# Four-layer GNN kernel on one core: the passes of the GCN layer joined in one stage with blocks opened together, and the edge product moved one visit ahead

## Chip, cores and metric

The kernel runs on one core of a Trainium2 chip. The metric is device time in microseconds (us) of one execution, and less is better. Of the engines, PE multiplies matrices (PEld is its weight load), DVE is the vector engine, ACT the scalar engine, POOL the general one, and SP only issues transfers and waits.

## Reference

3125 nodes carry 256 features each and 50000 edges, sorted by destination, carry 64. Four graph layers are applied, each as `x = layernorm(x + layer(x))`:

```python
# layer 0: three GCN passes (edges plus one loop per node)
h = relu(gcn(x, W1)); h = relu(gcn(h, W2)); out = gcn(h, W3)
#   gcn(h, W): h = h @ W.T; out = segment_sum(h[row] * dinv[row] * dinv[col], col) + b
# layer 1: one attention layer (softmax over the incoming edges of a node)
# layer 2: GIN with edge features
e = relu(edge_attr @ ee_w1 + ee_b1) @ ee_w2 + ee_b2
agg = segment_sum(x[src] + e, dst);  h = (1 + eps) * x + agg      # then an MLP 256-1024-1024-256
# layer 3: two attention layers
```

`deg` (edges into a node) gives `dinv = rsqrt(deg + 1)`.

## Kernel before

The 3125 nodes are 25 blocks (`NB`) of 125 (`P`). The program is a chain of stages, each one block of instructions per engine with a barrier of all engines behind it.

**Windows and edges.** `stage_edges` turns the edge list into dense matrices: for each block of destinations the counts of edges from every source (`a_dram`, 128 x 3125), a mask for the attention layers (`m_dram`), and per destination the sum of `relu(edge_attr @ ee_w1 + ee_b1)` with the degree in its last column (`e_dram`). A block has three sub-blocks of 42 destinations (75 in all). A sub-block takes the pairs of 128-edge tiles that its destinations touch: a *visit* handles one pair, 254 visits in all, of which 75 are the first of a sub-block. In a visit

- SP loads the pair's edge features (`ea`, two slots in turn); each load waits for the landing of the load before it,
- ACT makes their high half and a copy (`features`: `f_hilo`, `f_low`), DVE the low half (`low_features`, L402),
- PE multiplies them with the weights (the *edge product*, L529 and L530, into one bank `mlp`), and ACT applies the relu (L487),
- DVE marks sources and destinations of both tiles (`marks_of`, L424 and L425) and the destinations once more for the sum (L433),
- PE adds up the *counts* (L541, six matmuls) and the *sum* over edges (L547, two f32 matmuls, four records).

In a first visit PE also clears a bank (L536), and DVE and ACT copy out the sub-block before it (L410, L411, L477); in every third one DVE writes a block's mask (L395). POOL stores finished blocks. When all are stored, SP reads the degree column of `e_dram` into `k.deg` (L336), and the stage ends.

**GCN passes.** `stage_first_split` scales the node features and splits them in a high and a low half of 16 bits (`parts`), five groups of five blocks one after the other. `stage_aggregate` is then run three times, each a stage of its own, and a fourth time for the GIN layer behind `stage_norm_split`. It takes the 25 blocks in order; in step s

- DVE adds the loops to the diagonal of the block's counts, for the block after this one (`loops`, L918),
- PE sums: 25 matmuls of 512 columns (L845, the *sums* of block s), counts against `parts`,
- ACT and DVE put the halves together (`z`), find the largest entry, scale (L884 to L929, L888),
- PE transposes the block before (L856, *turn*), ACT and DVE split it again (L893, L946), and PE multiplies the one before that with the layer's weights (L866, *weigh*),
- DVE finishes it (L965) and writes the next pass's `parts` (L584, L586).

The counts come through a ring of five buffers, loaded by SP. A pass starts when DVE has split its weights (`own.split`) and added the first loops. In the second pass DVE also folds the projections of the later attention layers, behind its fifth step; SP loads them at that pass's start.

## Time and profile before

| | |
|---|---|
| time, median of 3 runs | 3200.91 us (3200.7 to 3204.31) |
| profiled execution: time | 3200.01 us |
| profiled execution: span | 3198.4 us, 53038 instructions |
| PE, DVE, ACT busy | 2784.9, 2420.8, 1483.1 us |
| edge stage, first to last sum | about 38 to 749 us |
| GCN: split and three passes | about 769 to 1300 us |
| GIN: split and pass | about 1699 to 1884 us |

Times in the rows below count from the start of the span. A row of the timeline gives start, length, engine, line, and in brackets how long the engine stood idle before it and what ended that. Records of matmuls that follow each other overlap by some 0.16 us, as their ends are modelled.

### The profile page before, as it was taken

The numbers are of one execution on the slowest core, as the hardware profiler recorded it, in microseconds if no ns is written. First come the engines' busy times: TensorE is split into PE (matmuls) and PEld (weight loads), VectorE is DVE, ScalarE is ACT, GpSimd is POOL, SyncE is SP. The second block draws the span as 40 slices with busy tenths as digits, with TensorE's granted clock in tenths as the row PEclk, the third lists the DMA queues.
The fourth block names the chain that finished last, engine by engine and source line by source line (L and its number), as shares of the span: only waits on it lengthen the run. The fifth ranks groups of instructions, "written<-read, shape, count | busy, mean of one in ns | idle before, by whom it ended". The sixth has DMA issues, their size and how long they took to land. (4 is left out here: it accounts for less than half of the span.)

```text
span 3198.4 us, 53038 instructions
## 1 busy us (share of the span) xinstructions
PE 2784.9 (87%) x14072; PEld 1926.0 (60%) x14073; DVE 2420.8 (76%) x5668; ACT 1483.1 (46%) x2967; POOL 92.7 (3%) x143
## 2 busy tenths in 40 slices
PE   4999999994998999688896979999976999879887
PEld 2544444442665656477784656767655777757775
DVE  5899999995555545789985757777767898588886
ACT  1455555553111111355562225666645665545556
POOL 0000011110000000000000001000000000000001
PEclk9999999997999999889998989999988999989999
DMA  2122334444333333433314521000014342233321
GB/s 70 50 90 92 112 112 132 131 138 147 131 117 118 127 111 110 140 111 117 95 40 147 179 80 28 0 0 0 0 44 138 122 128 73 85 118 121 121 61 41
DMA packets 194056, 302.13 MB, mean 94 GB/s; under 512 B 33372, under 2 KB 170607, under 8 KB 193942
## 3 DMA queue, kind: packets, MB, share of 16 engines
q1 hardware_dynamic: 181014, 251.11, 25.4%
q0 software_dynamic: 12928, 49.65, 4.4%
q8 instruction: 53, 0.87, 0.1%
q14 instruction: 61, 0.50, 0.0%
HBM read 252.71 MB, written 47.98 MB: 94 GB/s over the span
## 5 line engine op out<-in xcount | busy, mean ns | idle before, releaser
L1516 PE MATMUL ps<-h_att,t_p 125*125 125x257 f32 x3750 | 863.7, 389 | 96.3 <-DVE t_p L1463 66.0
L1516 PEld LDWEIGHTS ps<-h_att,t_p 125*125 125x125 f32 x3750 | 703.1, 191 | 249.2 <-DVE t_p L1463 109.7
L1342 ACT ACTIVATE t_e<-t_rrow,q 125x625 f32<-125x625 f32 x375 | 303.5, 809 | 277.4 <-DVE t_p L1463 274.4
L1452 DVE TENSOR_TENSOR t_e<-t_e 125x1250 f32<-125x1250 f32 (+1 forms) x195 | 274.1, 1406 | 70.5 <-ACT t_e L1344 69.1
L1463 DVE SCALAR_TENSOR_TENSOR t_p<-t_e,m_counts 125x625 f32<-125x625 f32 x375 | 298.9, 805 | 27.8 <-PE ps L1516 16.5
L845 PE MATMUL ps<-parts_a,a_ring 125*125 125x512 f16 x1250 | 281.9, 383 | 42.9 <-DVE a_ring L918 42.9
L487 ACT ACTIVATE r_e<-ps 125x512 f32<-125x512 f32 x254 | 152.0, 598 | 324.8 <-PE ps L530 324.8
L1344 ACT ACTIVATE t_e<-t_rrow,q_slope 125x625 f32<-125x625 f32 x375 | 300.2, 801 | 0.0
L425 DVE TENSOR_SCALAR marks<-t_iota,begin,key 125x1050 f16<-125x1050 uint16 x508 | 280.0, 551 | 0.1
L541 PE MATMUL ps<-marks,low_hot 125*128 125x504 f16 x1524 | 273.5, 313 | 0.0
L547 PE MATMUL ps<-r_e,dst_hot 125*42 125x257 f32 x1016 | 272.7, 391 | 0.0
L845 PEld LDWEIGHTS ps<-parts_a,a_ring 125*125 125x125 f16 x1250 | 170.8, 138 | 137.8 <-DVEq L690 43.7
L1377 DVE SCALAR_TENSOR_TENSOR m_qmax<-m_masks,q,m_qmax 125x625 f32<-125x625 bf16 x288 | 249.7, 867 | 3.7
L529 PE MATMUL ps<-w_hi_e,f_hilo 128*125 128x256 f16 x508 | 132.5, 285 | 78.5 <-DVE f_hilo L402 73.6
L541 PEld LDWEIGHTS ps<-marks,low_hot 125*128 125x128 f16 x1524 | 131.0, 98 | 97.3 <-issue 3.2
L529 PEld LDWEIGHTS ps<-w_hi_e,f_hilo 128*125 128x125 f16 x508 | 69.3, 136 | 192.2 <-issue 149.1
L424 DVE TENSOR_SCALAR low_hot<-lo_iota,low 125x128 f16<-125x128 f16 x508 | 129.1, 254 | 60.0 <-PE ps L541 37.2
L547 PEld LDWEIGHTS ps<-r_e,dst_hot 125*42 125x42 f32 x1016 | 100.4, 118 | 109.7 <-issue 60.3
L845 PE MATMUL ps<-parts_c,a_ring 125*125 125x512 f16 x625 | 140.7, 382 | 28.0 <-DVE a_ring L918 28.0
L1664 PE MATMUL ps<-mw_hi,m_ut_hi 128*125 128x512 f16 x400 | 154.1, 385 | 10.6 <-ACT m_ut_hi L1744 10.5
L884 ACT ACTIVATE g_z_lo<-ps 125x256 f32<-125x256 f32 x75 | 28.7, 383 | 287.6 <-PE ps L845 287.6
L845 PE MATMUL ps<-parts_b,a_ring 125*125 125x512 f16 x625 | 144.5, 390 | 12.8 <-DVE a_ring L918 12.8
(275 smaller groups left out, 4275.4 us busy)
## 6 DMA issues: line engine op xcount, KB each, us to landing
a_ring<-a_dram SPq DMA_DIRECT2D x100, 781.2 KB, 4.3
m_masks<-m_dram SPq DMA_DIRECT2D x75, 781.2 KB, 6.0
m_counts<-a_dram SPq DMA_DIRECT2D x75, 781.2 KB, 4.6
ea<-in_eaT SPq DMA_DIRECT2D x255, 125.0 KB, 2.1
a_dram<-a_out POOLq DMA_DIRECT2D x25, 781.2 KB, 3.9
m_dram<-m_out POOLq DMA_DIRECT2D x25, 781.2 KB, 3.9
gi_staged<-in_L_gnn_w SPq DMA_DIRECT2D x10, 512.0 KB, 6.0
xs<-in_x POOLq DMA_DIRECT2D x1, 3125.0 KB, 35.2
```

The costliest lines, as they stand in the source:

```text
L425: dve.tensor_scalar(marks[:, i], k.t_iota[:].rearrange("p c w -> p (c w)"), begin, key[:, tile[i]], ALU.add, ALU.is_equal).then_inc(s_mark ...
L529: pe.matmul(mlp[:, i], f_hilo[:, i, :], w_hi[:], start=True, stop=False, skip_group_check=True)
L541: mm = pe.matmul(k.ps[:, 3 * h + m, 0:(end - c) * W], low_hot[:, i, :], marks[:, i, c * W:end * W], start=(first and i == 0 and m < 2), st ...
L547: mm = pe.matmul(esum(h), dst_hot[:, i, :], r[:, i, :], start=False, stop=False, skip_group_check=True)
L845: mm = pe.matmul(k.ps[0:P, bank, :], a_ring[0:P, i, c * P:(c + 1) * P], parts[:, c, :], start=(c == 0), stop=(c == NB - 1))
L1342: act.activation(e[:, m, 0, c % 2, :], rrow[:, 0].rearrange("p j n -> p (j n)"), ACT.Exp, bias=k.q[:, c:c + 1])
L1344: act.activation(e[:, m, 1, c % 2, :], rrow[:, 1].rearrange("p j n -> p (j n)"), ACT.Exp, bias=k.q_slope[:, c:c + 1]).then_inc(s_e, 1)
L1377: dve.scalar_tensor_tensor(qmax[:], chunk(masks, c), k.q[:, c:c + 1], qmax[:], ALU.add, ALU.max).then_inc(s_max, 1)
L1452: dve.tensor_tensor(x, x, e[:, m, 1, 0:many, :], ALU.max).then_inc(s_x, 1)
L1463: dve.scalar_tensor_tensor(p[:, p_slot(g, c)], e[:, m, 0, c % 2, :].rearrange("p (j n) -> p j n", j=GB), 1.0, chunk(counts, c), ALU.min, A ...
L1516: mm = pe.matmul(k.ps[0:P, j, 0:D + 1], p[:, p_slot(g, c), j, :], k.h[:, c, :], start=(c == 0), stop=(c == NB - 1))
L1664: pe.matmul(ps_m[1][:, n, :], ut_hi[:, 0, c, :], part_w[:, c, n * 512:(n + 1) * 512], start=(c == 0 and part_w is w2_hi), stop=False, skip ...
```

## The change

1. In the edge stage the edge product of visit t+1 stands between the counts and the sum of visit t, in one of two banks in turn. ACT makes the features of t+1 ahead of the relu of t, and DVE writes both tiles' marks first and the low half of t+1 behind them. `ea` has four slots instead of two.
2. POOL fetches each block's degree column behind that block's stores, on its own queue; SP's one transfer at the end is gone.
3. The first split and the three GCN passes are one stage (as are the split before GIN and the GIN pass). At the start PE sums three blocks together, five columns of counts for each as every group of `parts` comes ready; at a later pass it sums two blocks together, between the last turns and weighings of the pass before. Loops are added three blocks ahead, and PE turns block s-1 behind the sums of s. Five banks hold sums instead of three. (`TAIL_A`, `TAIL_B` and `TAIL_C` are 18, 21 and 24.)
4. The projections are loaded by POOL at the start of the joined stage.

```diff
-        ea = sb("ea", [128, 2, 2 * P], F32)
+        ea = sb("ea", [128, 4, 2 * P], F32)
-                sp.dma_start(k.deg[:], k.e_dram[:, :, D].rearrange("b p -> p b")).then_inc(s_deg, 16)
+                        pool.dma_start(col(k.deg, b), rows[:, D:D + 1]).then_inc(s_deg, 16)
                         marks_of(0)
-                        low_features()
                         marks_of(1)
+                        low_features(1)
                         dve.wait_ge(s_acc, t + 1)
...
                     def visit(first):
+                        features(1)
                         t = act.snap(done)
                         act.wait_ge(s_acc, t + 1)
-                        act.wait_ge(s_mlp, t + 2)
-                        act.activation(r[:, :, 0:D], mlp[:], ACT.Relu).then_inc(s_r, 1)
+                        act.activation(r[:, :, 0:D], mlp(t), ACT.Relu).then_inc(s_r, 1)
                         act.reg_add(done, done, 1)
-                        features()
...
+                def edge_product(ahead):
+                    t = pe.snap(done)
+                    pe.wait_ge(s_fcopy, t + (5 + ahead))
+                    pe.wait_ge(s_flo, t + (5 + ahead))
+                    out = mlp(t + ahead)
...
                             mm.then_inc(s_used[i], 1)
+                        edge_product(1)
                         pe.wait_ge(s_hot, t + 1)
                         pe.wait_ge(s_r, t + 1)
...
+                def opening(n, together):
+                    given = prelude.s_lo if n == 0 else s_parts[n - 1]
+                    def piece_of(first, end):
+                        pe.wait_ge(given, end)
+                        for s in range(together):
+                            sums(n, s, s, first, end)
+                    if n == 0:
+                        for m in range(NG):
+                            piece_of(m * GB, (m + 1) * GB)
+                    else:
+                        piece_of(0, TAIL_A)
+                        turn(n - 1, NB - 1, GB - 1)
+                        weigh(n - 1, NB - 2, GB - 2)
+                        piece_of(TAIL_A, TAIL_B)
+                        weigh(n - 1, NB - 1, GB - 1)
+                        piece_of(TAIL_B, TAIL_C)                 # 24
+                        piece_of(TAIL_C, NB)
...
+                for m in range(NG + 1):
+                    prelude.dve_group(dve, k, passes[0][0], m)
+                    if m == 1:
+                        loops(0, 0)
+                        loops(0, 1)
+                        loops(0, 2)
+                owns[0].split(dve)
...
-            stage_first_split(nc, k, ring, pa, owns)
-            stage_aggregate(nc, k, "g1", ring, False, pa, "gcn", owns[0], out_parts=pb)
-            stage_aggregate(nc, k, "g2", ring, False, pb, "gcn", owns[1], out_parts=pa, then=[p1, p3, p4])
-            stage_aggregate(nc, k, "g3", ring, True, pa, "last", owns[2])
+            stage_aggregate(nc, k, "gcn", ring, [(pa, "gcn", pb), (pb, "gcn", pa), (pa, "last", None)], 3, 2, owns,
+                            then=[p1, p3, p4])
```

In the edge stage, PE's program for a visit that is not a sub-block's first stood like this before (`w_hi_e`, `w_low_e` edge product; `marks` counts; `dst_hot` sum; ISA and REGISTER_ALU only set addresses and wait values).

```order
L529 MATMUL ps<-w_hi_e,f_hilo 125x256
L530 MATMUL ps<-w_low_e,f_low 125x256
L529 MATMUL ps<-w_hi_e,f_hilo 125x256
L530 MATMUL ps<-w_low_e,f_low 125x256
L539 ISA
L541 MATMUL ps<-marks,low_hot 128x504 x2
L541 MATMUL ps<-marks,low_hot 128x42
L539 REGISTER_ALU
L541 MATMUL ps<-marks,low_hot 128x504 x2
L541 MATMUL ps<-marks,low_hot 128x42
L544 REGISTER_ALU
L547 MATMUL ps<-r_e,dst_hot 42x257 x2
```

And this is the same visit on PE in the changed kernel.

```order
L549 MATMUL ps<-marks,low_hot 128x504 x2
L549 MATMUL ps<-marks,low_hot 128x42
L525 ISA
L530 ISA
L530 MATMUL ps<-w_hi_e,f_hilo 125x256
L531 MATMUL ps<-w_low_e,f_low 125x256
L530 ISA
L530 MATMUL ps<-w_hi_e,f_hilo 125x256
L531 MATMUL ps<-w_low_e,f_low 125x256
L553 REGISTER_ALU
L556 MATMUL ps<-r_e,dst_hot 42x257 x2
```

The four matmuls of the edge product have moved from the head of the visit to the place between counts and sum, and belong to the next visit.

On DVE the same visit stands like this in the changed kernel, where before the SCALAR_TENSOR_TENSOR on `f_hilo` stood between the first and the second pair of `low_hot` and `marks`.

```order
L424 TENSOR_SCALAR low_hot<-lo_iota,low 125x128
L425 REGISTER_ALU
L425 TENSOR_SCALAR marks<-t_iota,begin,key 125x1050
L424 ISA
L424 TENSOR_SCALAR low_hot<-lo_iota,low 125x128
L425 REGISTER_ALU
L425 TENSOR_SCALAR marks<-t_iota,begin,key 125x1050
L399 ISA
L402 SCALAR_TENSOR_TENSOR f_hilo<-ea,f_hilo 64x250
L433 REGISTER_ALU
L433 TENSOR_SCALAR dst_hot<-dst_iota,begin,dst_f 125x42
```

At the passage from the first to the second GCN pass, PE before ended the pass and passed a barrier (the UNCONDITIONAL_BRANCH rows) ahead of the next pass's sums.

```order
L866 MATMUL ps<-g_w_hi,g_zt_lo 125x256
L802 UNCONDITIONAL_BRANCH
L836 UNCONDITIONAL_BRANCH
L845 MATMUL ps<-parts_b,a_ring 125x512 x50
```

In the changed kernel PE's program at that passage holds the sums of two blocks of the next pass in pieces (36, 6 and 33 matmuls, the last with the third block's 25), around the last turn (L924) and the last two weighings (L938).

```order
L974 COMPARE_AND_BRANCH
L912 MATMUL ps<-parts_b,a_ring 125x512 x36
L924 MATMUL ps<-ident,gcn_z 128x125 x2
L938 MATMUL ps<-g_w_hi,gcn_zt_hi 125x256
...
L912 MATMUL ps<-parts_b,a_ring 125x512 x6
L938 MATMUL ps<-g_w_hi,gcn_zt_hi 125x256
...
L912 MATMUL ps<-parts_b,a_ring 125x512 x33
L924 MATMUL ps<-ident,gcn_z 128x125 x4
```

The barrier is gone, and 42 of the 50 matmuls of the two blocks stand ahead of the last weighing.

## Rows read from the trace of the kernel before

**Rows 1.** Windows: stretch; its length; busy us of PE, PEld, DVE, ACT, POOL; granted clock; DMA.

```profile
116.00:384.00 268.00, 255.72 (x1422) 131.32 (x1422) 242.34 (x749) 138.37 (x321) 16.33 (x27) 1.00 0.30 90
592.00:748.00 156.00, 139.68 (x782) 72.20 (x781) 142.15 (x438) 87.78 (x188) 19.84 (x33) 1.00 0.42 138
```

**Rows 2.** Timeline of the edge stage: one first visit's start, then one whole plain visit.

```profile
400.72 0.29 PE L529 MATMUL ps<-w_hi_e,f_hilo 128*125 128x256 f16 x1
...
403.64 0.29 PE L529 MATMUL ps<-w_hi_e,f_hilo 128*125 128x256 f16 x1 [0.26 <-DVE f_hilo L402]
...
404.10 1.06 PE L541 MATMUL ps<-marks,low_hot 125*128 125x504 f16 x6
...
404.86 0.26 DVE L424 TENSOR_SCALAR low_hot<-lo_iota,low 125x128 f16<-125x128 f16 x1
...
405.10 1.06 PE L547 MATMUL ps<-r_e,dst_hot 125*42 125x257 f32 x4
405.62 0.42 DVE L402 SCALAR_TENSOR_TENSOR f_hilo<-ea,f_hilo 64x250 f16<-64x250 f16 x1
...
406.18 0.29 PE L529 MATMUL ps<-w_hi_e,f_hilo 128*125 128x256 f16 x1
...
407.42 0.25 DVE L424 TENSOR_SCALAR low_hot<-lo_iota,low 125x128 f16<-125x128 f16 x1 [0.21 <-PE ps L541]
```

**Rows 3.** Groups by line, 0 to 1400 us: busy us, mean ns of one, idle before.

```profile
L529 PE MATMUL ps<-w_hi_e,f_hilo 128*125 128x256 f16 x508 | 132.5, 285 | 78.5 <-DVE f_hilo L402 73.6
```

**Rows 4.** Waits of SP's queue, 38 to 750 us: us in total, times, longest.

```profile
SPq L325 <- DMA ea<-in_eaT: 70.4, 72, 5.5
```

**Rows 5.** Issues of the edge-feature load, L325.

```profile
DMA to landing us min/median/max: 2.0/2.1/7.1
```

**Rows 6.** Page, DMA issues: count, KB each, median us to landing.

```profile
a_ring<-a_dram SPq DMA_DIRECT2D x100, 781.2 KB, 4.3
...
a_dram<-a_out POOLq DMA_DIRECT2D x25, 781.2 KB, 3.9
```

**Rows 7.** Timeline of the end of the edge stage.

```profile
760.75 0.35 SPq L336 DMA_DIRECT2D deg<-e_dram  x1
769.44 2.63 SPq L656 DMA_DIRECT2D a_ring<-a_dram  x5
```

**Rows 8.** Timelines of the first split and the first pass, and of PE at 813 us.

```profile
774.49 1.49 DVE L631 SCALAR_TENSOR_TENSOR parts_a<-parts_a,first_g 125x1280 f16<-125x1280 f16 x1
...
782.91 2.91 DVE L631 SCALAR_TENSOR_TENSOR parts_a<-parts_a,first_g 125x1280 f16<-125x1280 f16 x2
...
787.82 12.58 PE L845 MATMUL ps<-parts_a,a_ring 125*125 125x512 f16 x50 [38.97 <-DVE a_ring L918]
...
812.99 0.38 PE L845 MATMUL ps<-parts_a,a_ring 125*125 125x512 f16 x1
```

**Rows 9.** Timelines of PE at the passage from second to third pass.

```profile
1119.58 5.56 PE L845 MATMUL ps<-parts_b,a_ring 125*125 125x512 f16 x25
...
1128.93 0.60 PE L856 MATMUL ps<-ident,g_z 125*128 125x125 f32 x2 [2.92 <-DVE g_zt_lo L946]
...
1151.07 5.56 PE L845 MATMUL ps<-parts_a,a_ring 125*125 125x512 f16 x25
1157.34 2.97 PE L845 MATMUL ps<-parts_a,a_ring 125*125 125x512 f16 x13
```

**Rows 10.** Timeline of PE in the second pass, behind the folding.

```profile
1003.98 8.34 PE L845 MATMUL ps<-parts_b,a_ring 125*125 125x512 f16 x25 [8.92 <-DVE a_ring L918]
```

**Rows 11.** Timelines of the GIN stage: barrier, last group, start, fourth step.

```profile
1699.46 0.37 SPq L682 DMA_DIRECT2D gi_w<-in_L_gnn_ee_w  x1
...
1718.83 1.49 DVE L1206 SCALAR_TENSOR_TENSOR parts_c<-parts_c,p_g 125x1280 f16<-125x1280 f16 x1 [0.91 <-ACT p_g L1192]
...
1722.78 12.73 PE L845 MATMUL ps<-parts_c,a_ring 125*125 125x512 f16 x50 [27.99 <-DVE a_ring L918]
...
1748.09 0.38 PE L845 MATMUL ps<-parts_c,a_ring 125*125 125x512 f16 x1
```

More of the change, by code:

```diff
@@ L762, in __init__, with norm_factors @@
         self.s_hi, self.s_lo, self.s_cols = sem("mw_hi"), sem("mw_lo"), sem("mw_cols")
-def stage_aggregate(nc, k, name, ring, last_pass, parts, finish, own, out_parts=None, mw=None, then=()):
-    gin = finish == "gin"
+def norm_factors(dve, k, s_var, s_root):
+    for b in range(NB):
+        dve.bn_aggr(k.mv[:, b, :], k.stats[:, b, :])
+    dve.drain()
+    dve.tensor_scalar(k.rstd[:], k.mv[:, :, 1], LN_EPS, None, ALU.add).then_inc(s_var, 1)
+    dve.tensor_copy(k.mean[:], k.mv[:, :, 0])
+    dve.wait_ge(s_root, 1)
+    dve.reciprocal(k.rstd[:], k.rstd[:])
+    dve.drain()
@@ L772, in stage_aggregate @@
+def stage_aggregate(nc, k, name, ring, passes, at_once, ahead, owns, mw=None, then=()):
+    gin = mw is not None
+    TAIL_A, TAIL_B, TAIL_C = 18, 21, 24
     with ExitStack() as ctx:
@@ L776, in stage_aggregate @@
         a_ring = ring.tile
-        before = ring.passes * NG * 16
-        ring.passes += 1
-        brow = own.brow
         for projection in then:
@@ L804, in _ @@
             def _(sp):
-                for projection in then:
-                    projection.load(sp)
+                for i in range(GB):
+                    ring.load(sp, k, i, i)
+                for own in owns:
+                    own.load(sp)
                 if gin:
@@ L828, in _ @@
                 if gin:
                     sp.wait_ge(mw.s_cols, 64)
-                if not last_pass:
-                    for i in range(GB):
-                        sp.wait_ge(s_agg, NB - GB + i + 1)
-                        ring.load(sp, k, i, i)
+            if then:
+                @block.gpsimd
+                def _(pool):
+                    for projection in then:
+                        projection.load(pool)
             @block.tensor
             def _(pe):
-                pe.wait_ge(own.s_split, 1)
@@ L871, in _, with sums @@
-                for i in range(GB):
-                    step(i, i)
-                with pe.Fori(1, NG) as it:
-                    for i in range(GB):
-                        step(it * GB + i, i, it)
-                for i in range(2):
-                    step(NB + i, i)
+                def sums(n, s, i, first, end):
+                    parts = passes[n][0]
+                    if first == 0:
+                        pe.wait_ge(s_loop[n], s + 1)
+                    for c in range(first, end):
+                        mm = pe.matmul(k.ps[0:P, bank_of(i), :], a_ring[0:P, i, c * P:(c + 1) * P], parts[:, c, :],
+                                       start=(c == 0), stop=(c == NB - 1), skip_group_check=True)
+                    if end == NB:
+                        mm.then_inc(s_agg[n], 1)
@@ L906, in _, with loops @@
             @block.vector
             def _(dve):
[L908 to L916 removed]
+                def loops(n, s):
+                    if s >= NB:
+                        n, s = n + 1, s - NB
+                    if n == len(passes):
+                        return
+                    i = s % GB
+                    dve.wait_ge(ring.loaded[i], (n * NG + s // GB) * 16 + 16)
```

448 lines of the change are left out of this document (221 added, 227 removed).

## The prediction, made before the changed kernel ran

> **What bounds the kernel now.** I read the windows first, to see which engine each stage is short of, then one visit of the edge stage and the passages between the stages in the timeline, and last the waits of SP's queue. The attention layers and the MLP, most of the 3198 us, are not touched, so all comes from four places.
>
> *Edge stage.* In its late part DVE is busy 142.15 of 156 us and PE 139.68, in its middle 242.34 and 255.72 of 268 [rows 1]: no engine has much room. A plain visit takes 2.54 us (first L529 at 403.64, next at 406.18) [rows 2]. Follow what ends each wait: the counts start at 404.10; when those of the first tile are done, DVE begins its marks of the next visit (404.86), then the low half (L402, 405.62 to 406.04), and 0.14 us later PE starts the edge product (406.18). So the visit is a ring PE, DVE, PE, in which neither engine is full: DVE idles 0.21 us before L424 (407.42), and PE waits at L529, 73.6 us in total by the groups [rows 3]. The ring, not an engine, sets the 2.54.
>
> *Between the stages* PE does nothing: 38.97 us before the first pass [rows 8], 27.99 before GIN [rows 11], and it stops 8.92 us in the second pass while DVE folds [rows 10].
>
> **The edge product moved.** It leaves the ring: the low half is now written for the next visit, and PE needs it only behind the counts. What bounds a visit then is an engine's own work. PE: the sum's records end at 405.10 + 1.06 = 406.16, and records that follow each other overlap by 0.16, so without the wait L529 would start at 406.00: 0.18 less, 2.36 us. DVE: 2.54 less its idle 0.21, 2.33; if L424 could follow as closely as records do, 0.09 less still. I take 2.37, 0.17 less, for the 254 - 75 = 179 plain visits (L529 counts 508, two a visit [rows 3]): 30 us. A first visit (400.72 to 403.64, 2.92 us [rows 2]) is full on DVE with its copies, so the move gives it little itself, but PE can run on while DVE catches up in the plain visits behind it: 0.1 us each, 8 us. Together **38 us**. Bounds: where DVE pays 0.12 us more for each pair of marks it no longer overlaps, a plain visit gains 0.05, in all 10 us; at most DVE's idle time falls away, 25.7 us of 268 and 13.9 of 156, 9.3% of the stage's 632 us in these windows and between: 59.
>
> Moved with it: ACT makes the features ahead of the relu, so a late load now holds the sum of the visit before. Four slots of `ea` cover a slow one, but the loads are in series: landing 2.1 us in the median [rows 5], and some 0.2 us to the next issue, is 2.3 us a visit, near the new 2.37. SP already waited on the landing 72 times [rows 4]. I charge nothing above the 2.37, but it is rival B.
>
> **The degree column.** SP issued it at 760.75, when the mask store had landed, and the next stage began at 769.44 [rows 7]: 8.7 us. Now 24 of the 25 columns are fetched long before, and the last is issued ahead of the last mask store, which it pushes back by one POOL issue, some 0.7 us. Gain **8 us**; at least 4 if the last column lands as late as a store does (3.9 [rows 6]).
> A POOL transfer lands as fast as SP's of the same size, 3.9 us against 4.3 [rows 6], while DVE is nine tenths busy [rows 1]. The Trainium skill (SBUF — State Buffer, SBUF: two separate sides) says against this that descriptors of a POOL-issued DMA cannot be written while DVE runs an operation that takes both its ports, so such a DMA starves behind DVE. By that rule the 25 fetches would be late, by the rows they are not; POOL has room for them in either case.
>
> **The opening of the GCN stage.** Before, groups of `parts` were ready from 774.49 + 1.49 = 776.0 to 785.8, PE began at 787.82, and the fifth block's sums at 812.99 [rows 8]. Count from the stage's start, 769.44: 6.5, 16.4, 18.4, 43.6. Now PE starts at about 7, when the first group is there. DVE then has the loops of three blocks to add; the third block's buffer is the third of five loads issued together, each 4.3 us alone [rows 6], so I put it at 8 to 11 (the projections' loads, now POOL's, share the wires). The groups follow at 11.4, 14.2, 17.1 and 18.6, and PE takes 15 x 0.213 = 3.2 us for each (5.56 for 25 with the last record's tail), the first ones at half clock. Opening done at 24.5, up to 28 if the buffer is late. The fourth block's sums take 5.3; then DVE, which must still finish steps 1 and 2, holds PE's turns for some 5 us, and the fifth block starts at 35.4 to 38 instead of 43.6. Less 1 us at half clock after that stop: **5 us** (1 to 8).
>
> **The passages.** Before, from the end of the last sums (1119.58 + 5.4 = 1125.0) to the fourth block's sums at 1157.34 it took 32.4 us [rows 9]. Now: the turn and weighing behind the sums 0.9, 36 matmuls 7.7, turn and weighing 0.9, 6 matmuls 1.3, last weighing 0.7, a wait of 0.7 for block 23's parts, 6 matmuls 1.3, a wait of 0.9 for block 24's, 2 matmuls 0.4: 14.9 us, and two blocks are summed. The third takes 5.3; turn, turn and weighing with one exposed chain of ACT and DVE 2.2. Sum 22.4, so 10 us less at each of two passages: **20 us** (7 to 10.5 each).
>
> **The fold.** DVE's block of work stays where it was, but the loops of the next blocks are in already. Before, PE lost 8.92 us of waiting and 8.34 - 5.56 = 2.8 of half clock [rows 10]. Now it still has the sums of one more block, 6.27 us a step (1151.07 to 1157.34 [rows 9]), and then waits at the turn for a chain of some 2 us: 11.7 - 6.3 = 5.4 lost, plus the chain. Gain **4 us** (0 to 6).
>
> **GIN.** The same opening without the split of degrees: groups ready up to 1718.83 + 1.49, PE at 1722.78, fifth block at 1748.09 [rows 11], that is 20.9, 23.3 and 48.6 behind the stage's start. Now the last group is there at 21.6 (loops in between), and PE, which began at 9, is done at 26.7; fourth block 32.2; DVE, with the edge rows and MLP weights to do as well, holds it until 40.2. That is 8.4 less; half clock again costs some of it: **7 us** (3 to 9).
>
> The clock: after 2.92 us of idling PE's next matmuls took 0.60 for two instead of 0.38, and 25 took 8.34 instead of 5.56 [rows 9, 10]; its granted clock was full (1.00, the 2.4 GHz level) wherever it was kept busy [rows 1]. The joined passages stop it for under 1 us at a time, and I charge no half clock there.
>
> **Sum.** 38 + 8 + 5 + 20 + 4 + 7 = 82. The profiled execution's time was 3200.0 us at a span of 3198.4; 3200.0 - 82 = **3118 us**. The median of the runs is 0.9 above it, which changes nothing.
>
> **Rivals.**
> *A, forecast:* about 3118, edges giving 28 to 48. Chance 0.60.
> *B, the edge stage gives little*, 10 to 20 us: loads in series (2.3 us plus the slow ones, up to 7.1 [rows 5]) or DVE's lost overlap become the visit's bound. For: the waits of rows 4, and DVE's 91% in the late part. Against: many first visits are longer than a load. 3200 - 10 - 44 = 3146 down to 3136. Chance 0.20.
> *C, the openings give nothing*: DVE owes three blocks' steps at once, 5 us each, and PE's turns wait until it has caught up. Then GCN's opening, GIN and the fold give 0 and the passages 14: 3200 - 38 - 8 - 14 = 3140. Chance 0.08.
> *D, more*: the late edge visits get DVE's whole idle time, 55 us: 3101. Chance 0.08.
> *E, slower:* one mechanism, in the edge stage. A load waits for the landing of the one before, and now the features of t+1 stand ahead of the relu of t on ACT, and the low half ahead of L433 on DVE: late loads hold everything behind them. Loads in series bound the stage at 254 x (landing + 0.2). The stage now takes some 711 us (38 to 749); it must take over 755, a landing of 2.8 us in the mean, before the other terms' 44 us are eaten up; at 2.9 it is 787, and the time 3200 + 76 - 44 = 3232. The small columns would have to cost every load 0.7 us; all 3125 entries together took 8.7 us [rows 7], 0.35 for one block's, once in ten loads. Chance 0.04.
>
> The cases inside 3094 to 3144 hold at least 8 in 10: edges 10 to 59 with the other terms mostly in the middle. Faster by over 0.2% (6 us, about what a measurement of this kernel tells from no change) 0.94, within 0.2% 0.02, slower 0.04.
>
> **What the profile will show.** Plain visits at 2.36 to 2.40 us from count to count, PE waiting under 0.1 at the edge product; if B, waits on `ea` in ACT's rows. The stage after the edges starts 12 to 13 us behind the last sum instead of 20.6. Sums of the next pass directly behind the last Fori step, pauses of under 1 us between the pieces, and the pass's fourth block some 22 us behind the last sums. In the openings, PE stopping once for 1.5 to 4 us behind the fourth block. I am wrong if plain visits stay above 2.45, or if DVE's backlog stops PE repeatedly in the steps behind an opening.

## The result, and where the predicted time went

The changed kernel takes 3156.93 us in the median of four runs (3155.71 to 3157.33), the kernel before 3201.1 (3200.7 to 3204.31) beside it: a ratio of 0.986, 95% interval 0.9845 to 0.9876. That is 44 us less, where 82 were forecast; the time lies 13 us above the range. The profiled execution took 3155.71 us at a span of 3154.2, and its granted clock is 0.957 in the mean, 0.955 before: the clock is no part of the answer.

**The edge stage** first, since it was to give 38 us. All rows of the line of the visit's sum, first and last start (us), in the kernel before and then in the changed one:

```profile
L547 PE MATMUL ps<-r_e,dst_hot x1016: 377/382/655, 41.0 to 748.5; 125*42 125x257 f32 x170
```

```profile
L556 PE MATMUL ps<-r_e,dst_hot x1016: 377/382/655, 46.4 to 733.9; 125*42 125x257 f32 x170
```

The last sum begins 14.6 us earlier, not 38. The windows of the changed kernel, to be laid beside [rows 1] (the second is shifted with the stage's end):

```profile
116.00:384.00 268.00, 264.05 (x1457) 129.10 (x1456) 240.84 (x766) 154.39 (x330) 22.79 (x35) 1.00 0.30 92
577.00:733.00 156.00, 150.75 (x810) 71.64 (x808) 143.18 (x453) 96.94 (x194) 28.51 (x45) 1.00 0.44 143
```

PE is now busy 264 of 268 us and DVE still 241: the ring of [rows 2] is gone, and PE is full by its own records. The timeline of PE and DVE shows a sub-block's second visit, from DVE's emptying of the sub-block before it, and then a plain visit (columns as in [rows 2]):

```profile
413.50 0.19 DVE L410 CAST a_out<-ps 128x42 f16<-128x42 f32 x1
413.62 0.41 DVE L411 TENSOR_SCALAR e_out<-ps 42x257 f32<-42x257 f32 x1
...
414.47 0.26 DVE L424 TENSOR_SCALAR low_hot<-lo_iota,low 125x128 f16<-125x128 f16 x1 [0.45 <-issue]
...
415.28 1.22 PE L549 MATMUL ps<-marks,low_hot 125*128 125x504 f16 x6
...
415.85 0.42 DVE L402 SCALAR_TENSOR_TENSOR f_hilo<-ea,f_hilo 64x250 f16<-64x250 f16 x1
...
416.58 0.32 PE L530 MATMUL ps<-w_hi_e,f_hilo 128*125 128x256 f16 x1
...
417.16 1.06 PE L556 MATMUL ps<-r_e,dst_hot 125*42 125x257 f32 x4
...
418.16 1.07 PE L549 MATMUL ps<-marks,low_hot 125*128 125x504 f16 x6
...
419.08 0.30 PE L530 MATMUL ps<-w_hi_e,f_hilo 128*125 128x256 f16 x1
```

From product to product this plain visit takes 419.08 - 416.58 = 2.50 us: product to sum 0.58, sum to counts 1.00, counts to product 0.92. Plain visits were to take 2.36 to 2.40, and above 2.45 was the prediction's own sign of being wrong. In the second visit before it, counts to product takes 416.58 - 415.28 = 1.30. The groups, to be laid beside [rows 3]:

```profile
L530 PE MATMUL ps<-w_hi_e,f_hilo 128*125 128x256 f16 x510 | 136.7, 293 | 42.8 <-DVE f_hilo L402 36.4
```

and the waits of SP's queue, beside [rows 4]:

```profile
SPq L326 <- DMA ea<-in_eaT: 183.4, 157, 5.8
```

PE waits less for the low half, 36.4 us against 73.6. Nearly all that is left lies at the stage's start: 27.4 us ahead of the first product and 9.0 in four stops of the first 25 visits; later it never stops there for 0.15 us. SP waits for its own last load in 157 places instead of 72, so the loads do stand in series. Whether that costs anything, the experiments had to say.

**The degree column** was to give 8 us. The rows of POOL's queue at the stage's end (first the kernel before, then the changed one; duration min/median/max in ns, start), SP's wait for the column in the kernel before (us in total, times, longest), and the first ring load of the changed kernel:

```profile
L303 POOLq DRAIN  x1: 8232/8232/8232, 761.0 to 761.0; - x1
```

```profile
L304 POOLq DRAIN  x1: 10274/10274/10274, 746.5 to 746.5; - x1
```

```profile
SPq L303 <- DMA deg<-e_dram: 4.8, 1, 4.8
```

```profile
756.99 2.82 SPq L624 DMA_DIRECT2D a_ring<-a_dram  x5
```

SP's column, issued at 760.75 [rows 7], had landed at 760.75 + 0.35 + 4.8 = 765.9 and was not what the next stage waited for: POOL's DRAIN, the instruction with which POOL ends its part of the stage, ran beside it, 8.23 us, to 769.2. Now the DRAIN takes 10.27, and from the last sum to the next stage's first load it is 756.99 - 733.9 = 23.1 us instead of 769.44 - 748.5 = 20.9: a loss of 2.

**The opening of the GCN stage.** PE and DVE:

```profile
763.89 3.90 PE L912 MATMUL ps<-parts_a,a_ring 125*125 125x512 f16 x10 [29.63 <-DVE a_ring L1023]
...
772.90 20.71 PE L912 MATMUL ps<-parts_a,a_ring 125*125 125x512 f16 x85 [0.71 <-DVE parts_a L815]
...
797.73 0.62 PE L924 MATMUL ps<-ident,gcn_z 125*128 125x125 f32 x2 [1.84 <-DVE gcn_zt_lo L1054]
...
799.67 6.31 PE L912 MATMUL ps<-parts_a,a_ring 125*125 125x512 f16 x25
```

```profile
769.82 0.23 DVE L1023 TENSOR_TENSOR a_ring<-a_ring,ident 125x125 f16<-125x125 f16 x1 [5.36 <-DMA a_ring<-a_dram]
```

PE starts 6.9 us behind the stage's start (7 forecast), but the third ring buffer is there only 12.8 behind it, where I had put 8 to 11, DVE stands 5.4 us before it, and the fifth block's sums begin 42.7 behind the start instead of 35.4 to 38; before it was 43.6 [rows 8]. They run in part at half clock: from 797.7 to 800.6 the granted clock was 0.51, the lower of its two levels (1.2 GHz). By the sixth block (806.69 against 819.26 before) 49.7 stands against 49.8, and the opening has gained 0.1.

**The passages** came as forecast. PE from the second to the third pass:

```profile
1094.12 5.56 PE L912 MATMUL ps<-parts_b,a_ring 125*125 125x512 f16 x25
...
1100.39 7.93 PE L912 MATMUL ps<-parts_a,a_ring 125*125 125x512 f16 x36
...
1109.03 1.46 PE L912 MATMUL ps<-parts_a,a_ring 125*125 125x512 f16 x6
...
1111.43 1.51 PE L912 MATMUL ps<-parts_a,a_ring 125*125 125x512 f16 x6 [0.28 <-DVEq L1081]
1113.59 6.04 PE L912 MATMUL ps<-parts_a,a_ring 125*125 125x512 f16 x27 [0.65 <-DVEq L1081]
...
1121.74 4.48 PE L912 MATMUL ps<-parts_a,a_ring 125*125 125x512 f16 x20
```

The last sums end at 1094.12 + 5.4 = 1099.5 and the fourth block's begin at 1121.74: 22.2 us, 22.4 forecast, 32.4 before [rows 9]. Two passages gain 20.

**The fold:** PE waits 6.54 us at the turn, and the block behind it takes 6.88.

```profile
984.31 0.65 PE L924 MATMUL ps<-ident,gcn_z 125*128 125x125 f32 x2 [6.54 <-DVE gcn_zt_lo L1054]
...
986.25 6.88 PE L912 MATMUL ps<-parts_b,a_ring 125*125 125x512 f16 x25
```

Against [rows 10], 8.92 and 8.34 for the same two, that is 2.4 + 1.5, nearly 4 us of less stopping. From the sums of the sixth block to those of the ninth, with the stop between them, it is 27.9 us (965.94 to 993.84) against 30.7 (988.6 to 1019.3), a gain of 2.8.

**GIN:** the first ring load, the opening, and the fifth block's sums.

```profile
1662.14 2.75 SPq L624 DMA_DIRECT2D a_ring<-a_dram  x5
...
1671.01 23.73 PE L912 MATMUL ps<-parts_c,a_ring 125*125 125x512 f16 x100 [13.54 <-DVE a_ring L1023]
...
1703.84 6.49 PE L912 MATMUL ps<-parts_c,a_ring 125*125 125x512 f16 x25
```

Behind the stage's start PE begins at 8.9 (9 forecast) and reaches the fifth block at 41.7 (40.2 forecast, 48.6 before [rows 11]): 6.9 us. The groups of the sums in the kernel before, first and last start:

```profile
L845 PE MATMUL ps<-parts_a,a_ring x1250: 377/379/657, 787.8 to 1294.1; 125*125 125x512 f16 x179
...
L845 PE MATMUL ps<-parts_c,a_ring x625: 377/379/659, 1722.8 to 1878.8; 125*125 125x512 f16 x157
```

In the changed kernel the last sums begin at 1258.6 and 1835.3 (its rows stand in the last section). So GIN's stage takes 1835.3 - 1662.1 = 173.2 us to its last sum instead of 1878.8 - 1699.5 = 179.3, a gain of 6.1. A further 1.7 lies between the last sum of the GCN passes and GIN's stage (403.6 us instead of 405.3), and 0.7 behind GIN's last sum.

The parts of the two profiles add up: 14.6 - 2.1 + 0.1 + 20.2 + 2.8 + 1.7 + 6.1 + 0.7 = 44.1 us, of the 44.2 by which their spans differ.

### The profile page after: what moved, and what is told of

The parts are those of the page before. It is cut to its first block and busy times, and to the rows that moved or that the text cites. A ratio compares the mean times of both kernels' runs of the same rounds, so it can differ in the third digit from the quotient of the medians.

```text
span 3154.2 us, 53653 instructions
## 1 busy us (share of the span) xinstructions
PE 2799.9 (89%) x14076; PEld 1912.7 (61%) x14077; DVE 2400.3 (76%) x5669; ACT 1510.0 (48%) x2967; POOL 121.6 (4%) x180
## 5 line engine op out<-in xcount | busy, mean ns | idle before, releaser
L549 PE MATMUL ps<-marks,low_hot 125*128 125x504 f16 x1524 | 283.6, 316 | 7.1 <-DVE marks L425 6.8
L549 PEld LDWEIGHTS ps<-marks,low_hot 125*128 125x128 f16 x1524 | 116.5, 98 | 184.7 <-DVE marks L425 97.6
L469 ACT ACTIVATE f_hilo<-ea 128x250 f16 x255 | 105.3, 413 | 252.7 <-PE ps L531 161.7
L489 ACT ACTIVATE r_e<-ps 125x512 f32 x254 | 151.9, 598 | 53.0 <-PE ps L556 53.0
L530 PE MATMUL ps<-w_hi_e,f_hilo 128*125 128x256 f16 x510 | 136.7, 293 | 42.8 <-DVE f_hilo L402 36.4
L1804 ACT ACTIVATE m_ut<-ps,mw_cols 128x125 f32<-128x125 f32 x400 | 145.5, 498 | 21.1 <-PE ps L1715 21.1
L1724 PE MATMUL ps<-mw_lo,m_ut_hi 128*125 128x512 f16 x400 | 153.1, 383 | 0.0
L402 DVE SCALAR_TENSOR_TENSOR f_hilo<-ea,f_hilo 64x250 f16<-64x250 f16 x255 | 106.5, 418 | 55.3 <-ACT f_hilo L469 47.5
```

The costliest lines, as they stand in the source:

```text
L489: act.activation(r[:, :, 0:D], mlp(t), ACT.Relu).then_inc(s_r, 1)
L549: mm = pe.matmul(k.ps[:, 3 * h + m, 0:(end - c) * W], low_hot[:, i, :], marks[:, i, c * W:end * W], start=(first and i == 0 and m < 2), st ...
L1724: pe.matmul(ps_m[1][:, n, :], ut_hi[:, 0, c, :], part_w[:, c, n * 512:(n + 1) * 512], start=(c == 0 and part_w is w2_hi), stop=False, skip ...
```

## The experiments

Each kernel is the changed one with the edit shown, but for `edges_only`. A ratio is that to the kernel before, run beside it on the same chip; the changed kernel itself has 0.986. Differences of under some 3 us between kernels that were not measured side by side are not read as effects.

**The edge part alone.** The kernel before with the whole edge stage of the changed one, degree column left as it was.

> The kernel before with only the edge stage's part of the change: product of the next visit between counts and sum, four load slots, mlp in two banks; the degree column is read at the stage's end on SP as before, and splits and passes are as before. By the split read from the two traces (last sum 748.5 to 733.9) it gains 14.6 us: 3184 to 3190 against 3201. A rival split, in which the edge part gains its predicted 38 us and the other parts lose some of it again, gives 3163; a gain of 0 to 5 us would say that the column on POOL or the rest had moved the edge stage.

3181.97 us, 0.9934 (0.9918 to 0.9951): 21.5 us by the medians, a little more than expected, and 18.6 by the last sum (729.9 against 748.5). `deg_sp`, below, has the same edge stage line for line and its last sum at 733.2: single profiles of this stage differ by some 3 us, nearly all of it in the first 80 us. So the edge part is worth 15 to 21 us, the rest is not eaten elsewhere, and the predicted 38 is out.

**Loads, and the PE's order.** `no_loads` takes the loads of `ea` out of the loop, `f16_sum` makes the visit's sum 16 bits wide, `both` does both.

```diff
+                for i in range(4):
+                    sp.dma_start(ea[:, i, :], eaT[:, i * 2 * P:(i + 1) * 2 * P]).then_inc(s_pre, 16)
+                sp.wait_ge(s_pre, 64)
...
-                        sp.dma_start(ea[:, bass.ds(t % 4, 1)].rearrange("p a e -> p (a e)"),
-                                     eaT[:, bass.ds(at_tile * P, 2 * P)]).then_inc(s_ea, 16)
+                        sp.sem_inc(s_ea, 16)
```

```diff
-        dst_hot = sb("dst_hot", [P, 2, W], F32)
+        dst_hot = sb("dst_hot", [P, 2, W], F16)
-        r = sb("r_e", [P, 2, D + 1], F32)
+        r = sb("r_e", [P, 2, D + 1], F16)
```

> Changed kernel, but the edge stage loads its four ea slots once ahead of its loop and then works on these; the load of every visit is left out (so the edge features of nearly all visits are left out of the computation). The stage's 254 visits now take 691.8 us from first counts to last (2.73 each), 2.48 in the median of the plain ones. Theory L (loads stand in series, each is issued when the one before has landed, and that period, landing 2.1 to over 2.4 plus 0.23, holds the visits above the PE's own order): the median plain visit stays at 2.48, its mean falls from 2.7 to about 2.5, and 30 to 50 us go: 3107 to 3127. Rival P (the PE's own order and the emptying of finished sub-blocks hold the visits, the loads only fill the gaps): the gain stays under 10 us, 3147 to 3157.

3138.23 us, 0.98 (0.9784 to 0.9816): 19 us less, between the two theories. The windows of the counts alone (columns as in [rows 1], with only PE and PEld; six records a visit) show where, first the changed kernel, then `no_loads`:

```profile
40.00:110.00 70.00, 26.52 (x132) 10.14 (x130) 0.93 0.25 79
```

```profile
40.00:110.00 70.00, 30.05 (x168) 12.22 (x168) 1.00 0.09 35
120.00:300.00 180.00, 75.58 (x414) 30.96 (x414) 1.00 0.10 39
```

In the first 70 us there are 168 / 6 = 28 visits instead of 22, six visits or 15 us. From 120 to 300 us the changed kernel has 414 records as well: **without a single load the visits there are just as long**. The wait in SP's row is real and costs nothing there; theory L holds for the first 25 visits. By the starts of the counts, the last sum comes 19.3 us earlier, and of these 3.3 lie ahead of the first counts, 14.8 in the first 25 visits, and only 1.2 in the 229 behind them.

> Changed kernel, but the two operands of the visit's sum (dst_hot and r) are 16 bits wide instead of 32, so the sum is less exact. On the PE the sum then no longer takes 0.249+0.217+0.221 us and the step from the last sum matmul to the next 16-bit one no longer 0.31; the PE's order falls to about 2.1, under DVE's 2.24. Theory P (the PE's order is the bound of a plain visit): the median plain visit falls from 2.48 to 2.25 to 2.35, 25 to 40 us in all, 3117 to 3132. Rival L (the series of loads, 2.1 median landing plus 0.23, is as strict): the median falls a little, but the mean visit stays, under 12 us in all, 3145 to 3157.

3150.75 us, 0.9825 (0.9806 to 0.9843), 6 us less. The time is rival L's, but the visits are theory P's: behind the first 25, a visit in a sub-block's middle (neither first, second nor last) falls from 2.48 to 2.28 us in the median, while the first visits rise from 2.60 to 3.19 in the mean and take most of it back.

> Both edits at once: no load per visit (edge features left out after the first four) and the sum in 16 bits. If both the PE's order and the series of loads hold the changed kernel's visits, the two together give more than the sum of each alone, and what is left is DVE's steps at 2.24 us: a plain visit of 2.25 to 2.3, 254 visits in 575 to 610 us instead of 692, 3040 to 3075 us in all. If one alone had been the bound, this would be within 5 us of that one's kernel.

3117.35 us, 0.973 (0.9714 to 0.9746), 40 us less, more than 19 + 6: either edit alone leaves the other's limit. PE in `both`, counts, product, sum, counts:

```profile
201.43 1.25 PE L552 MATMUL ps<-marks,low_hot 125*128 125x504 f16 x6
202.78 0.32 PE L533 MATMUL ps<-w_hi_e,f_hilo 128*125 128x256 f16 x1
...
203.36 0.40 PE L559 MATMUL ps<-r_e,dst_hot 125*42 125x257 f16 x2
203.70 1.25 PE L552 MATMUL ps<-marks,low_hot 125*128 125x504 f16 x6
```

A plain visit takes 2.27 us, and from sum to counts it is 0.34 in place of 1.00. So 2.48 to 2.50 was PE's own order, and the next limit, DVE's steps, stands at 2.27. But the forecast of 3040 to 3075 was missed by 42: only 59 of the 254 visits stand in a sub-block's middle, and with the sum in 16 bits its first visits took 3.1 to 3.2 us in the mean, where DVE empties the sub-block before.

**Who makes the visits behind an emptying late?** `empty_act` moves DVE's two emptying operations to ScalarE. It also reorders ScalarE: the features, made one visit further ahead, now stand behind the relu and the large emptying. The part on ScalarE:

```diff
                     def visit(first):
-                        features(1)
                         t = act.snap(done)
                         act.wait_ge(s_acc, t + 1)
                         act.activation(r[:, :, 0:D], mlp(t), ACT.Relu).then_inc(s_r, 1)
                         act.reg_add(done, done, 1)
+                        of = None if isinstance(s, int) and s == 0 else earlier(s, h, part, b, side)
+                        if first and of:
+                            empty(*of)
+                        features(1)
+                        if first and of:
+                            empty_small(*of)
```

> Changed kernel, but the finished sub-block is emptied by ScalarE alone: VectorE's two emptying operations (0.20 and 0.41 us) move to ScalarE, behind its features of the visit, and ScalarE's large one (1.01 us) stays ahead of them. In the changed kernel, and as much in no_loads, the plain visits behind the second take 2.48, the second of a sub-block 2.86, the last 2.63 to 2.98. Theory E (VectorE's emptying, 0.6 us and an issue gap of 0.45, makes marks and low features of the visit behind the first late, and so the product): the second visit falls to 2.5, the last to 2.65 to 2.75 (0.15 is the zeroing on the PE), 15 to 30 us in all: 3127 to 3142. Rival F (ScalarE's emptying is what delays the next features; now it is longer): second visits of 2.9 to 3.2, 0 to 20 us slower.

3151.18 us, 0.9846 (0.9831 to 0.9861), against 0.986: 6 us, less than the 15 expected at least. The last sum moved from 733.9 to 720.6, 13 us, of which 10 lie behind the first 25 visits: in the median a second visit that is not also the last fell from 2.89 to 2.63, and those in the middle stayed at 2.48, so that the new order on ScalarE did not show there. The stages behind, whose code is the same, took some of the 13 back (below). DVE in its timeline, the start of the second visit's work:

```profile
405.06 0.25 DVE L422 TENSOR_SCALAR low_hot<-lo_iota,low 125x128 f16<-125x128 f16 x1 [0.61 <-issue]
```

The two operations are gone, but DVE still starts its marks 0.6 us late, now by an issue gap alone. Theory E is right for part of the delay (rival F, longer visits, did not come). The gap, at the start of the sub-block's inner loop, is left; how much of the rest it explains, and what causes it, was not tried.

**What ends the edge stage.** Three kernels on POOL's DRAIN, and one that cuts the load of the node rows.

```diff
                     pool.sem_inc(s_mfree, 1)
+                    pool.drain()
```

> Changed kernel, but the degree column is read as before: one transfer on SP at the edge stage's end, none of the 25 on POOL. In the changed kernel's trace the DRAIN of POOL at the stage's end takes 10.27 us with 126 transfers issued by POOL so far, in the kernel before 8.23 with 101, that is 0.082 per transfer. Theory D (the DRAIN is what ends the stage, and pays for every transfer that POOL issued): the DRAIN is 8.2 us again, SP's column hides under it, and the kernel gains 2 us (and up to 2 more in the stage itself, where the columns share the DMA engines with the loads): 3153 to 3156. Rival (the column's own read at the end is on the path, as my prediction had it): it loses 8, 3165.

3152.37 us, 0.984 (0.9822 to 0.9858). The DRAIN is 8.23 us again:

```profile
L305 POOLq DRAIN  x1: 8232/8232/8232, 745.6 to 745.6; - x1
```

From the last sum (733.2) to the next stage it is 20.9 us, as before the change. The column on POOL costs 2 us there, and by the medians some 4 in all; it gains nothing.

> Changed kernel, but POOL reads each block's degree column twice, the second time into a tile that is written over later: 25 more transfers on POOL, of next to no bytes. Theory D: the DRAIN at the edge stage's end is 10.27+25x0.082 = 12.3 us, the kernel 2 to 4 us slower, 3159 to 3161. Rival (its length comes from the bytes outstanding or from the last transfers' landing): it stays at 10.3, within 0.5 us, and the kernel with it.

3154.29 us, 0.9847 (0.9829 to 0.9865), and both theories missed:

```profile
L304 POOLq DRAIN  x1: 2107/2107/2107, 751.4 to 751.4; - x1
```

With 151 transfers issued the DRAIN took 2.1 us, not 12.3. So its length is not 0.082 us times all transfers so far, and why it is short here stays open. The 8 us won there were spent again in this profile: 4 by a last sum at 737.7, 3 behind GIN's last sum.

> Changed kernel with one instruction more: POOL drains in each block of the edge stage, behind its last store's landing, where it has time. Theory D: each of these 25 drains pays for the 5 transfers of its block (0.4 us, hidden, since POOL waits for its next block), and the one at the stage's end shrinks from 10.27 to under 1 us: gain 9 to 10 us, 3147 to 3148. Rival: the long DRAIN is a fixed cost of the stage's end (or grows with the program's whole transfers, drained or not) and stays at 10.3: no change, or up to 2 us slower.

3150.65 us, 0.9838 (0.982 to 0.9856). All 25 drains, the last of them at the stage's end:

```profile
L357 POOLq DRAIN  x25: 458/458/553, 189.3 to 747.2; - x25
```

0.46 us for the five transfers of a block, in which POOL has nothing else to do. At the stage's end 0.05 us of DRAIN are left, and the next stage begins 748.41 - 734.4 = 14.0 us behind the last sum instead of 23.1. The expected 9 to 10 us are in the profile (9.1), the medians show 6.

`x_spread` is `pool_drain` with

```diff
-                pool.dma_start(k.xs[:], x.rearrange("(b p) d -> p b d", p=P)).then_inc(s_x, 16)
...
+                    pool.dma_start(blk(k.xs, b), x[b * P:(b + 1) * P] if isinstance(b, int)
+                                   else x[bass.ds(b * P, P)]).then_inc(s_x, 16)
```

> The kernel of pool_drain, and the one load of all node rows (3.2 MB, issued by POOL at 25.7, 35.5 us to landing) is cut into one load per block, issued in that block's turn. Without any load of ea the first 25 visits took 2.58 each, in the changed kernel 3.17, with landings of ea up to 7.3 us; all later visits were within 0.03 of each other. Theory X (the series of ea loads binds only while the node rows are on the DMA engines): the first 25 visits take 2.55 to 2.65, and 12 to 15 us go beyond pool_drain's, 3132 to 3136. Rival (the series of loads binds as soon as anything else is on the engines): the delay is only spread over the stage with the pieces, gain under 4 us beyond pool_drain's.

3134.18 us, 0.9783 (0.9766 to 0.9801): 16.5 us beyond `pool_drain`. Counts alone, as above:

```profile
40.00:110.00 70.00, 30.04 (x168) 12.22 (x168) 1.00 0.21 55
```

168 records, as without any load. The series of loads bound the first 80 us only because 3.2 MB of node rows were on the DMA engines then. Cut into 25 pieces they cost less, but not nothing: against `pool_drain` the first counts start 5.4 us earlier and the first 25 visits take 15.1 less, and the visits behind them 3.7 more.

**The opening.** `proj_late` has `pool.wait_ge(s_agg[0], 1)` ahead of the projections' loads, `at_once_1` passes 1 for `at_once`.

> Changed kernel, but POOL issues its 12 loads of projection weights in the joined GCN stage only when the first block's sums are complete, not at the stage's start. In the changed kernel they are issued from 757.5 to 764, beside the first five ring loads, and the third ring buffer lands 12.8 us behind the stage's start (769.8). Theory O (these loads hold up the ring, and the ring the opening): the third buffer lands 8 to 9 us behind the stage's start, and the sums of block 5 begin 3 to 5 us earlier than the 49.7 behind it: gain 3 to 5, 3152 to 3154. Rival (the opening is bound by VectorE's and ScalarE's splits, so that an earlier ring only waits): under 1 us.

3151.4 us, 0.9847 (0.9832 to 0.9862).

```profile
763.77 0.23 DVE L1024 TENSOR_TENSOR a_ring<-a_ring,ident 125x125 f16<-125x125 f16 x1 [1.42 <-DMA a_ring<-a_dram]
```

```profile
762.36 23.77 PE L913 MATMUL ps<-parts_a,a_ring 125*125 125x512 f16 x100 [29.95 <-DVE a_ring L1024]
...
792.19 6.33 PE L913 MATMUL ps<-parts_a,a_ring 125*125 125x512 f16 x25
...
799.22 5.56 PE L913 MATMUL ps<-parts_a,a_ring 125*125 125x512 f16 x25
```

DVE waits 1.4 us for the third buffer instead of 5.4, PE sums four blocks without a stop, and from its first matmul to the sixth block's sums it takes 36.9 us instead of 806.7 - 763.9 = 42.8. That is 5.9 us, and theory O holds, a little above its 3 to 5. Behind the stage's start (755.46 here) the third buffer is used at 8.3 and the fifth block's sums begin at 36.7, where the prediction had them. The 12 loads that POOL issued at the stage's start had held up the ring loads that SP issued beside them.
The Trainium skill (DMA: Bandwidth & Descriptors, Issuing engines are not separate DMA queues) says as much: transfers started by different engines run on the same 16 DMA engines and interleave. By that rule, moving the projections to POOL's queue could take them off SP's sequencer, not off the ring's path, and these two traces agree, with 5.4 and 1.4 us of waiting.

> Changed kernel, but in the opening of the first GCN pass only block 0 is summed piece by piece beside the splits, and blocks 1 and 2 are summed whole behind it (at_once 1 in place of 3, passages unchanged). Theory B (three blocks at once do save the time of two blocks' sums, which the splits cover): 8 to 12 us slower, 3165 to 3169. Rival C (blocks at once give nothing here, since sums(3) and sums(4) then run at half clock and in a backlog): within 2 us of the changed kernel, or faster.

3158.74 us, 0.9861 (0.9846 to 0.9876). Theory B falls.

```profile
762.97 2.36 PE L912 MATMUL ps<-parts_a,a_ring 125*125 125x512 f16 x5 [30.11 <-DVE a_ring L1023]
772.61 2.39 PE L912 MATMUL ps<-parts_a,a_ring 125*125 125x512 f16 x5 [7.28 <-DVE parts_a L815]
...
806.74 5.56 PE L912 MATMUL ps<-parts_a,a_ring 125*125 125x512 f16 x25
```

With one block at once PE waits 7.28 us at one stop of the opening, but then it runs through: from 787 to 813 us its granted clock was 1.00, where the changed kernel stops and falls to 0.51. Behind each stage's start (756.07 and 756.99) the sixth block's sums begin at 50.7 against 49.7. As long as the third buffer is late, three blocks at once are worth some 1 us; with the buffer early (`proj_late`) one block at once was not tried.

**Together.** `best` has the drains, the pieces of node rows, the late projections and one more drain before the last six output stores; `best2` adds `empty_act`'s edit, and the names with f16 the 16-bit sum.

> The changed kernel with what the runs so far suggest: POOL drains in each block of the edge stage, the node rows are loaded in 25 pieces, the projection loads wait for the first block's sums, and POOL drains once more before the last six output stores. From x_spread's 3134: 3 to 5 less by theory O, 1.6 less for the last DRAIN (2.09 us for 25 stores): 3127 to 3131. If theory O falls: 3132 to 3134.

3126.11 us, 0.9761 (0.9748 to 0.9774), a little under the forecast range.

> The kernel best with the operands of the visit's sum in 16 bits (a less exact sum). With the loads undisturbed the series of ea loads takes 2.1+0.23 = 2.33 us a visit, DVE's steps 2.24 to 2.28 (measured at 2.28 without loads), the PE's order about 2.1. Theory: plain visits 2.33 to 2.36 instead of 2.48, while first visits of a sub-block rise to 3.0 to 3.1 (DVE's emptying, as in f16_sum): net 8 to 16 us less than best, 3112 to 3121. Rival: as f16_sum against the changed kernel, 6 us.

3112.74 us, 0.9715 (0.9702 to 0.9728): 13 less, as expected.

> The kernel best with emptying on ScalarE alone. By theory E the 253 visits come near the PE's order, 2.48 with 0.15 more at each of 74 zeroings, 640 to 655 us in place of 679: 3102 to 3112 against best's 3126. By rival F: 3126 to 3146.

3120.01 us, 0.9751 (0.9738 to 0.9764): 6 less than `best` by the medians, and the intervals of the ratios overlap. 3102 to 3112 was forecast by theory E.

> The kernel best_f16 with emptying on ScalarE alone (sum of the visit in 16 bits). There VectorE's steps of 2.28 bind and its emptying adds 0.8 at each of 74 first visits (3.2 against 2.3). By theory E these 60 us go but for what the series of ea loads at 2.33 and the masks keep: visits of 2.35 to 2.5 in the mean, 595 to 630 us in place of 671: 3055 to 3080. By rival F: no better than best_f16's 3113.

3104.0 us, 0.9699 (0.9686 to 0.9713); 3055 to 3080 was forecast, by the same overrating of theory E: the gap that `empty_act` left on DVE was not in it. With the sum left exact, `best` or `best2` is the version to keep, 31 to 37 us below the changed kernel.

## Why the prediction was wrong

**Edge product moved, 38 us forecast, 15 to 21 found: the step that failed.** The term that was mis-sized is PE's own order in a plain visit, 30 of the 38 us. The prediction said that "the sum's records end at 405.10 + 1.06 = 406.16, and records that follow each other overlap by 0.16, so without the wait L529 would start at 406.00: 0.18 less, 2.36 us". It took PE's free time from the modelled end of a 32-bit matmul. In the changed kernel, where no wait stands there, the next work starts 1.00 us behind the sum's start, not 0.90, and the product to what follows it is 0.58, where before, with the counts behind it, it was 0.46; against that, counts to product is 0.92, where counts to sum was 1.00. 0.10 + 0.12 - 0.08 is the 0.14 by which 2.36 became 2.50. `both` shows it as a cause: with the sum in 16 bits the 1.00 is 0.34 and the visit 2.27. A visit in a sub-block's middle so gains 0.04 to 0.07 us, not 0.17.
The Trainium skill (Perfetto Trace Analysis, Tensor Engine Instruction (MATMUL, LD_WEIGHTS)) says that the end of a TensorE record is an estimate from the instruction's size, not observed. The trace agrees: starts of the next work tell what a kind of matmul costs, 1.00 and 0.34 here, its ends did not.

**First visits, 8 of the 38.** They gain far more, and the ones behind them lose. From the start of the counts of one visit to that of the next, in both traces and behind the first 25 visits, a sub-block's first visit fell from 3.07 to 2.60 us in the mean. But the emptying of DVE, 0.6 us and an issue gap, now falls on the second: 2.86 instead of 2.55, and 3.00 instead of 2.71 where it is also the last. In sums the first visits gain 34 us, the second ones lose 22, and all others gain 5.5, together 17.6. So the plain visits, all 179 priced at a gain of 30 us, lost some 17, and the whole gain lies in the first visits. The prediction let "PE run on while DVE catches up"; it cannot run on, since the counts of the second visit need marks, and the product behind them the low half, that DVE writes only behind its emptying (counts to product 1.30 above, 0.92 in the plain visit). `empty_act` shows part of that, 13 us in the stage, though with ScalarE's order changed as well.

**Loads in series** was rival B, and its time of 3136 to 3146 was nearest to the result, but the nearness is luck: its series of loads costs something only while the node rows load. B's other ground, DVE's lost overlap, did not come: DVE's steps stand at 2.27 in `both`, under the 2.33 that the prediction allowed.

**Degree column, +8 forecast, -2 found: the second step that failed.** "SP issued it at 760.75 ... and the next stage began at 769.44: 8.7 us" took what stood last for what ended the stage. The column had landed 5.2 us behind its issue; what ran to 769.2 were the 8.23 us of DRAIN on POOL, which stood in the rows of the queue, not in the timeline of the engines. The 25 fetches on POOL made it 2.0 us longer. The next stage, forecast at 12 to 13 us behind the last sum (from 20.6, where the rows give 20.9), began at 23.1, and with the drains of `pool_drain` at 14.0.

**GCN opening, 5 forecast, 0.1 found.** PE's start was as forecast, 6.9. The third buffer "at 8 to 11" came at 12.8, because "the projections' loads share the wires" was named and not priced. DVE stood before it, and the next group of `parts`, forecast at 11.4, was ready at 15.9 (771.36 + 1.48 - 756.99). `proj_late` gives 5.9 us back and has the fifth block at 36.7, inside the forecast's 35.4 to 38: the rest of that chain held.

**Passages 20 (20.2), fold 4 (2.8), GIN 7 (6.1 to 6.9)** held, with their chains of turns, weighings and short waits (the pieces listed for a passage add up to 14.8 us, not 14.9).

**Rivals C to E.** C's 3140 had the openings at nothing; GCN's was, GIN's was not. D fell with the plain visits. E, slower by late loads, needed a mean landing above 2.8 us; it was 2.4 in the mean, 2.1 in the median. The chances for faster, within 0.2% and slower had the sign right. The range was too narrow, since B's case was taken with all other terms whole: from its 3146, edges of 15 instead of 10, the column at -2 instead of 8 and the opening at 0 instead of 5 make 3146 - 5 + 10 + 5 = 3156.

## What to carry to other kernels

Before an edit is credited with ending a stage, look at what every queue does there, DRAINs included, and ask which one ends with it. For the bound that an engine's own order sets, take start-to-start distances for each pair of neighbours, of the right type, and never the end of a modelled record; a pair that the old trace does not have is an open term and gets a range. Then ask of each operation that leaves one wait which visit it lands in next, as the emptying did here. A count of waits (SP's 157) says nothing of cost: take the thing away once, and look at the visits.

## What the runs showed of the hardware

- POOL's DRAIN at a stage's end took 8.23 us with 101 transfers issued, 10.27 with 126, 0.46 with five since the last drain, 0.54 with six (`x_spread`), and 2.11 with 151. From 101 to 126, and from five to six, that is 0.08 us a transfer. Why it is short again at 151 stays open.
- A 32-bit sum of two tiles (42 x 257 each) holds TensorE for 1.00 us until the next 16-bit matmul, the same in 16 bits for 0.34.
- Stages whose code was not touched took longer after some edits of the edge stage. From the ring's first matmul of the GCN passes to its last of GIN it is 1071.4 us in the changed kernel and 1076.1 in `empty_act` (their groups by tile, first and last start):

```profile
L912 PE MATMUL ps<-parts_a,a_ring x1250: 377/379/687, 763.9 to 1258.6; 125*125 125x512 f16 x179
...
L912 PE MATMUL ps<-parts_c,a_ring x625: 377/379/657, 1671.0 to 1835.3; 125*125 125x512 f16 x157
```

```profile
L919 PE MATMUL ps<-parts_a,a_ring x1250: 377/379/688, 751.0 to 1247.5; 125*125 125x512 f16 x179
...
L919 PE MATMUL ps<-parts_c,a_ring x625: 377/379/657, 1662.1 to 1827.1; 125*125 125x512 f16 x157
```

  By the same measure kernels that differ from the changed one only in SP's or POOL's part of the edge stage lie at 1070.8 to 1073.5 (`no_loads`, `deg_sp`, `deg_twice`, `pool_drain`, `x_spread`), while `f16_sum` and `both`, with two tiles of another type, have 1077.2 and 1076.6. In these two and in `empty_act`, 2 to 3 us of it lie between the last sum of the GCN passes and the first of GIN. Between `best` and `best2` it is 3.8 us. Nothing here tells the cause; it stays open.
